# Rings of 14 tiles, the last clip's rows ahead of all outputs, and gelu kept in PSUM, in a mixture-of-experts kernel

**Profile.** How to read it: one execution, slowest core, us unless ns; L and a number is a source line. 1 busy time by engine, 2 the same in 40 slices (tenths; PEclk the granted TensorE clock), 3 DMA queues, 4 the chain that set the end, 5 groups by cost and what they waited for, 6 DMA issues and landing times.

```text
span 416.6 us, 9459 instructions
## 1 busy us (share of the span) xinstructions
PE 296.1 (71%) x2960; PEld 271.4 (65%) x2961; DVE 293.9 (71%) x555; ACT 189.9 (46%) x471; POOL 253.9 (61%) x228
## 2 busy tenths in 40 slices
PE   3759977786683550378346399999999999995262
PEld 3649966676673440268235398998989899894151
DVE  0298799999899939898142448787878878784293
ACT  2993365363444653246032236565655656563000
POOL 5000003787787877877777777777777777777000
PEclk9965597596595585599698979999999999999565
DMA  8950000111111151133221223333233222320898
GB/s 264 350 150 1 0 2 13 39 46 46 47 38 46 41 148 38 38 91 105 65 71 57 76 83 96 90 88 90 83 85 89 84 78 85 83 82 1 299 390 237
DMA packets 38916, 39.70 MB, mean 95 GB/s; under 512 B 6048, under 2 KB 31906, under 8 KB 38896
## 3 DMA queue, kind: packets, MB, share of 16 engines
q1 hardware_dynamic: 28624, 21.77, 18.4%
q0 software_dynamic: 7040, 13.10, 9.4%
q10 hardware_dynamic: 3232, 4.59, 3.5%
HBM read 22.08 MB, written 18.27 MB: 97 GB/s over the span
## 4 chain that ended last, share of the span: by engine, by line
PE 40%; DVE 27%; issue 10%; POOL 8%; ACT 5%; DMA 5%; SPq 1%; POOLq 1%; ACTq 0%; DVEq 0%
DVE pr L722 6%; PE ps L524 6%; PE ps L602 5%; PE ps L617 5%; PE ps L618 5%; PE ps L616 5%; PE ps L603 5%; PE ps L604 5%; POOL slot_rows L314 4%; POOL expert_rows L340 4%; PE ps L591 3%; ACT junk L388 2%; DMA w1hi<-expert_rows 2%; DVE xh L761 2%; SPq L289 1%
## 5 line engine op out<-in xcount | busy, mean ns | idle before, releaser
L314 POOL DMA_INDIRECT slot_rows<-rows,idx x98 | 122.9, 1254 | 91.2 <-DVE idx L812 61.7
L340 POOL DMA_INDIRECT expert_rows<-pr,xa x112 | 124.8, 1115 | 38.2 <-issue 32.9
L467 ACT ACTIVATE pr<-ps,zscale 128x1024 f32<-128x1024 f32 x58 | 64.6, 1113 | 96.8 <-PE ps L604 96.8
L616 PE MATMUL ps<-w2hi,pr 128*128 x448 | 79.4, 221 | 0.0
L617 PE MATMUL ps<-w2lo,pr 128*128 x448 | 79.3, 221 | 0.0
L618 PE MATMUL ps<-w2hi,pr 128*128 x448 | 79.3, 221 | 0.0
L916 DVE TENSOR_SCALAR pr<-pr,hscale 128x1024 f16<-128x1024 f32 x57 | 42.9, 753 | 46.9 <-PE ps L618 46.9
L918 DVE SCALAR_TENSOR_TENSOR pr<-pr,hscale 128x1024 f16<-128x1024 f32 x57 | 73.2, 1284 | 2.0
L602 PE MATMUL ps<-pr,w1hi 128*128 128x256 f16 x232 | 65.7, 283 | 0.2 <-DVE pr L912 0.2
L524 PE MATMUL ps<-ident,pr 98*128 98x98 f32 x336 | 59.4, 358 | 8.8 <-DVE pr L743 8.8
L603 PE MATMUL ps<-pr,w1hi 128*128 128x256 f16 x232 | 65.5, 283 | 0.0
(11 more groups left out here) (141 smaller groups left out, 415.8 us busy)
## 6 DMA issues: line engine op xcount, KB each, us to landing
xa<-slot_rows SPq DMA_DIRECT2D x59, 130.0 KB, 2.2
big<-expert_rows SPq DMA_DIRECT2D x9, 448.0 KB, 7.4
x_all<-in_x SPq DMA_DIRECT2D x3, 784.0 KB, 14.2
big<-in_L_ffn_W ACTq DMA_DIRECT2D x1, 2048.0 KB, 13.0
out<-x_all SPq DMA_DIRECT2D x4, 490.0 KB, 7.0
expert_rows<-pr,xa POOLq DMA_INDIRECT x112, 2.3
slot_rows<-rows,idx POOLq DMA_INDIRECT x98
out<-x_all SPq DMA_DIRECT2D x3, 392.0 KB, 9.1
```

The source lines that it names most:

```text
L314: nc.gpsimd.indirect_dma_start(slot_dram, bass.IndirectOffsetOnAxis(idx[b][:, j, q:q + 1], 0), rows[b][:, j, q, :], None).then_inc(s_sc[b] ...
L340: nc.gpsimd.indirect_dma_start(y_dram, bass.IndirectOffsetOnAxis(xg[r][:, u, C:C + 1].bitcast(U32), 0), ysb[r][:, u, :], None, bounds_chec ...
L467: nc.scalar.activation(hf[k].rearrange("p (u f) -> p u f", u=2), ps_h[k], ACT.Gelu, scale=zscale[:, 0:1]).then_inc(s_gelu, 1)
L616: nc.tensor.matmul(dst, hh, hi[c], start=(c == 0), stop=False)
```

**Old kernel.**

| | before |
|---|---|
| time, median of 3 runs (lowest, highest) | 418.0 us (417.45, 418.49) |
| the profiled execution: time, span | 418.51 us, 416.6 us |
| busy: TensorE matmul, VectorE, GpSimd, ScalarE | 71%, 71%, 61%, 46% of the span |
| gelu, 58 times | 1,113 ns each |
| split, first and second pass, 57 times | 753 and 1,284 ns each |
| copy of the turned tile on VectorE, 59 times | 418 ns each |
| output kept by ScalarE, 112 times | 364 ns each |
| indirect DMA of rows, 98 times; of outputs, 112 times | 1,254 and 1,115 ns each |

**Computes.**

```python
x = x + conv(_ln_c(x), W_weight)        # softmax-weighted taps over time, 4 heads, 5 taps
t = _to_tokens(x)                       # 6272 x 128
t = t + ffn(_ln_t(t), Wr, W1, W2)
x = _from_tokens(t, x)

def _moe_forward(x, Wr, W1, W2):        # E = 8 experts, F = 512, TOP_K = 2
    xf = x.reshape(-1, d)
    probs = jax.nn.softmax(xf @ Wr, axis=-1)
    w, idx = jax.lax.top_k(probs, TOP_K)
    gates = jnp.zeros((n, e), xf.dtype).at[jnp.arange(n)[:, None], idx].add(w)
    def body(acc, expert):
        w1, w2, g = expert
        h = jax.nn.gelu(xf @ w1, approximate=False)
        return (acc + g[:, None] * (h @ w2), None)
    out, _ = jax.lax.scan(body, jnp.zeros_like(xf), (W1, W2, gates.T))
```

**Modification.**

- The rings of loaded tiles and of kept outputs have 14 cells instead of 8, so the loop over 56 tiles has 4 laps of 14 instead of 7 of 8. Nine of the cells lie where the loaded tiles lay before, and five in the other buffer of convolved pixels, whose loads wait for the last clip's products. The ring of turned tiles has 7 cells instead of 4.
- The number of tiles that are loaded ahead of the last clip's rows goes from 16 to 14, none of which waits for an output.
- GpSimd writes all 26 rows of the last clip first, and then the outputs. Before, from the eleventh row on, one tile's output came after every three rows, six in all.
- Gelu writes its result back into its PSUM bank instead of SBUF, and both passes of the split read it there. TensorE's next `up` into that bank waits for the split instead of for gelu.
- The turned tile is copied by ScalarE, ahead of gelu, instead of by VectorE behind the split; ScalarE's wait for the split is gone. VectorE builds the late table before its first split.

```diff
--- before.py
+++ after.py
@@ -30,7 +30,9 @@
 MT, SUB = 256, 2
 REGION = TOK + MT
 SLOT_TILES = 2 * TOK // MT + E - 1
-UN = 8
+UN = 14
+IN0 = 9
+TURNED = 7
 ITERS = SLOT_TILES // UN
 AHEAD = 3
 NTAB = SLOT_TILES + AHEAD
@@ -44,7 +46,7 @@
 WDOWN_BITS = 16
 WDOWN = 2.0 ** -WDOWN_BITS
 XSCALE = 256.0
-EARLY = 2 * UN
+EARLY = UN
 FIRST = 2 * P2 * J0 * (CLIPS - 2)
 assert J0 * P2 * CLIPS <= TOK and HALVES * JH == JALL
 assert SLOT_TILES % UN == 0
@@ -187,12 +189,12 @@
         def cells(room, at, n, count):
             return [room[:, at + r * n:at + (r + 1) * n] for r in range(count)]
 
-        xg = [a.rearrange("p (s w) -> p s w", s=SUB) for a in cells(xa_all[0], 0, SUB * ROW, UN)]
-        hf = cells(pr, 0, FC * MT, 2)
-        hhi = [a.bitcast(F16) for a in cells(pr, 2 * FC * MT, FC * MT // 2, 2)]
-        hlo = [a.bitcast(F16) for a in cells(pr, 3 * FC * MT, FC * MT // 2, 2)]
-        xT = [a.bitcast(F16) for a in cells(pr, 4 * FC * MT, MT, 4)]
-        ysb = [a.rearrange("p (s c) -> p s c", s=SUB) for a in cells(pr, 5 * FC * MT, SUB * C, UN)]
+        xg = [a.rearrange("p (s w) -> p s w", s=SUB) for a in (
+            cells(xa_all[0], 0, SUB * ROW, IN0) + cells(xa_all[1], 0, SUB * ROW, UN - IN0))]
+        hhi = [a.bitcast(F16) for a in cells(pr, 0, FC * MT // 2, 2)]
+        hlo = [a.bitcast(F16) for a in cells(pr, FC * MT, FC * MT // 2, 2)]
+        xT = [a.bitcast(F16) for a in cells(pr, 2 * FC * MT, MT, TURNED)]
+        ysb = [a.rearrange("p (s c) -> p s c", s=SUB) for a in cells(pr, 2 * FC * MT + TURNED * MT, SUB * C, UN)]
 
 
         YB = JH * C
@@ -257,6 +259,8 @@
             for b in range(2):
                 sp.wait_ge(s_sc[b], 16 + 16 * 2 * JN[b])
             for r in range(UN):
+                if r == IN0:
+                    sp.wait_ge(s_pr, 3 * CLIPS)
                 load(r, r, 0)
 
             sp.wait_ge(s_tab, 5)
@@ -264,16 +268,12 @@
             for e in range(E):
                 r0 = sp.value_load(table[0:1, 2 * NTAB + e:2 * NTAB + e + 1], min_val=0, max_val=E * REGION - MT)
                 sp.dma_start(slot_dram[ds(r0, MT), :].rearrange("(s p) w -> p s w", s=SUB), pad[:]).then_inc(s_padw, 16)
-            with sp.Fori(1, EARLY // UN) as it:
-                for r in range(UN):
-                    load(it * UN + r, r, it)
-
             for s in s_ysc:
                 sp.wait_ge(s, 16)
             sp.wait_ge(s_padw, 16 * E)
             for b in range(2):
                 sp.wait_ge(s_sc[b], 16 + 16 * 2 * (JN[b] + JN[b + 2]))
-            with sp.Fori(EARLY // UN, ITERS) as it:
+            with sp.Fori(1, ITERS) as it:
                 for r in range(UN):
                     load(it * UN + r, r, it)
             for r in range(AHEAD):
@@ -342,16 +342,8 @@
                         None, bounds_check=2 * TOK - 1, oob_is_err=False).then_inc(s_ysc[r], 16)
 
 
-            lead, per = 10, 3
-            i = 0
-            for k, (q, j) in enumerate([(q, j) for q in range(2) for j in range(J2)]):
-                if j == 0:
-                    choice(CLIPS - 1, q)
-                if k >= lead and (k - lead) % per == 0:
-                    combine(i, i)
-                    i += 1
-                dispatch(1, j, q)
-            for r in range(i, UN):
+            clip(CLIPS - 1, 1)
+            for r in range(UN):
                 combine(r, r)
             with pool.Fori(1, ITERS) as it:
                 for r in range(UN):
@@ -462,17 +454,22 @@
                     for k, (wf, hi) in enumerate(((w1f, w1hi), (w2f, w2hi))):
                         nc.scalar.activation(hi[:], wf, ACT.Copy, scale=wscale[:, k:k + 1]).then_inc(s_whi, 1)
 
+            def keep_turned(i, r):
+                act.wait_ge(s_T, i + 1)
+                nc.scalar.copy(xT[r % TURNED], ps_t[r % 2]).then_inc(s_xTc, 1)
+
             def gelu(i, k):
                 act.wait_ge(s_F1, i + 1)
-                nc.scalar.activation(hf[k].rearrange("p (u f) -> p u f", u=2), ps_h[k], ACT.Gelu,
-                                     scale=zscale[:, 0:1]).then_inc(s_gelu, 1)
-
+                nc.scalar.activation(ps_h[k], ps_h[k], ACT.Gelu, scale=zscale[:, 0:1]).then_inc(s_gelu, 1)
+
+            keep_turned(0, 0)
             for i in range(2):
+                keep_turned(i + 1, i + 1)
                 gelu(i, i)
             with act.Fori(0, ITERS) as it:
                 for r in range(UN):
                     i = it * UN + r
-                    act.wait_ge(s_split, i + 1)
+                    keep_turned(i + AHEAD, r + AHEAD)
                     gelu(i + 2, r % 2)
                     act.wait_ge(s_F2, i + 3)
                     act.wait_ge(s_ysc[r], it * (SUB * 16) + 16)
@@ -598,14 +595,13 @@
                     hi = w1hi[:, ds(w + c * C, C)]
                     lo = w1lo[:, ds(w + c * C, C)]
                     dst = ps_h[r % 2][:, c // 2, (c % 2) * MT:(c % 2 + 1) * MT]
-                    xhi, xlo = xT[r % 4][:, 0:MT], xT[r % 4][:, MT:2 * MT]
+                    xhi, xlo = xT[r % TURNED][:, 0:MT], xT[r % TURNED][:, MT:2 * MT]
                     nc.tensor.matmul(dst, hi, xhi, start=True, stop=False)
                     nc.tensor.matmul(dst, hi, xlo, start=False, stop=False)
                     ins = nc.tensor.matmul(dst, lo, xhi, start=False, stop=True)
                 ins.then_inc(s_F1, 1)
 
             def down(i, r, w):
-                pe.wait_ge(s_split, i + 1)
                 pe.wait_ge(s_ye, i + 1)
                 hi = [w2hi[:, ds(w + c * C, C)] for c in range(FC)]
                 lo = [w2lo[:, ds(w + c * C, C)] for c in range(FC)]
@@ -635,13 +631,15 @@
                     i = it * UN + r
                     pe.wait_ge(s_xTc, i + 2)
                     turn(i + AHEAD, r + AHEAD, it)
-                    pe.wait_ge(s_gelu, i + 1)
+                    pe.wait_ge(s_split, i + 1)
                     up(i + 2, r + 2, w[r + 2])
                     down(i, r, w[r])
 
 
             pe.wait_ge(s_ye, 2 + SLOT_TILES)
             pe.wait_ge(s_gelu, SLOT_TILES + 2)
+            pe.wait_ge(s_split, SLOT_TILES + 1)
+            pe.wait_ge(s_xTc, SLOT_TILES + AHEAD)
             for h in range(HALVES):
                 pe.wait_ge(s_ys, h + 1)
                 if h >= 4:
@@ -907,29 +905,21 @@
             weight_rest(1, w2f, w2hi, w2lo)
 
 
-            def keep_turned(i, r):
-                dve.wait_ge(s_T, i + 1)
-                nc.vector.tensor_copy(xT[r % 4], ps_t[r % 2]).then_inc(s_xTc, 1)
-
             def split(i, k):
                 dve.wait_ge(s_gelu, i + 1)
-                TS(hhi[k], hf[k], hscale[:, 0:1], None, ALU.mult).then_inc(s_hh, 1)
+                hi, lo = (a[k].rearrange("p (u f) -> p u f", u=2) for a in (hhi, hlo))
+                TS(hi, ps_h[k], hscale[:, 0:1], None, ALU.mult).then_inc(s_hh, 1)
                 dve.wait_ge(s_hh, i + 1)
-                STT(out=hlo[k], in0=hf[k], scalar=hscale[:, 0:1], in1=hhi[k],
+                STT(out=lo, in0=ps_h[k], scalar=hscale[:, 0:1], in1=hi,
                     op0=ALU.mult, op1=ALU.subtract).then_inc(s_split, 1)
 
-            for i in range(AHEAD):
-                if i == 2:
-                    late_table()
-                keep_turned(i, i)
+            late_table()
             split(0, 0)
             with dve.Fori(0, ITERS) as it:
                 for r in range(UN):
                     i = it * UN + r
                     dve.wait_ge(s_F2, i + 2)
                     split(i + 1, (r + 1) % 2)
-                    dve.wait_ge(s_F1, i + 1)
-                    keep_turned(i + AHEAD, r + AHEAD)
 
 
             def sums(h):
```

**Predicted.** Bound first by GpSimd, then TensorE: rows end 219.5, tile 11 kept at about 230, plus 126 and 5 gives 361 against 380; GpSimd ends at about 365 against 383. So 418 - 18 = 400 us, range 394 to 411.

**Outcome.** Faster: a run takes 3.5% less time than it did.

| | before | after |
|---|---|---|
| time, median | 418.25 us | 403.41 us |
| ratio, 95% interval | | 0.965, 0.960 to 0.970 |
| profiled execution: span | 416.6 us | 401.5 us |
| ScalarE keeps tile 4, 10, 11, 55 at | 196.81, 245.27, 248.31, 380.29 us | 196.95, 214.29, 226.31, 365.21 us |

The times of tiles are the starts of ScalarE's output copies, the first being tile 0; they show that the whole difference of the spans, 15.1 us, stands in the last line: 380.29 - 365.21.

What follows compares the result with a forecast made beforehand.

Steps and rivals of the forecast that it cites:

- the stretching of the issues: GpSimd's output issues: 1.25 us beside VectorE's first pass of the split, 0.96 to 1.0 alone; the pass from PSUM no longer stretches them.
- an issue alone: GpSimd's output issue with no first pass of VectorE's split beside it, taken as 0.96 to 1.0 us.
- the split at an estimated 2.6 us: VectorE's split per tile grows from 2.03 us to an estimated 2.6, below 2.87, and should not bind.
- The rival in which TensorE, now waiting for the split, slows to 3.5 us a tile: Split from PSUM takes over 3.2 us, 44 tiles take 154, the kernel 424 us; chance of a slower kernel 0.03.
- the 5 us of lap starts: TensorE's three lap starts after the pause, about 5 us together, added to 126 us for 44 tiles.
- 16 rows left at 198.7 us: GpSimd's remaining last-clip rows take 16 x 1.3 = 21 us, ending at about 219.5; TensorE goes on some 6 us later.
- 361 us predicted for the last kept tile: TensorE's path: tile 11 kept at about 230, 44 tiles 126 us, three lap starts about 5; 380 before.
- The GpSimd bound of 365: Second bound, by outputs: 56 tiles of two issues at 2.6 us, 146 behind 219.5, end at about 365, against 383.

**Why the prediction was right, and which terms were off.**

The prediction said 400 us, range 394 to 411, from 418. The kernel took 403.4 us, a gain of 14.8 us where 18 were forecast.

**What made the gain.** Before the change TensorE starved from 197 to 245 us: each further tile's load waited for an output that stood behind rows of the last clip on GpSimd, and six tiles took 48.5 us where 17 would do. With 14 cells and all rows first, one pause of 12 us between two kept tiles is left, and tile 11 is kept at 226.3 us instead of 248.3. This is the main cause, and both halves are needed. All rows first with 8 cells took 419.5 us against 417.5 of the kernel before on the same chip. With gelu's result in PSUM and the turned tile on ScalarE, the old rings and order took 413.3 us, 14 cells in the old order 417.3, and 14 cells with all rows first 403.4: the longer ring by itself costs 4 us, as from tile 11 on its lap starts make the tiles take 138.9 us instead of 132.6, and with the new order it gains 10. Without gelu in PSUM, ring and order together took 411.3, a gain of 6. GpSimd has the same 138 issues for the last clip and all outputs in either order; what counts is that every tile from the fifteenth on waits for all rows, so twelve output issues ahead of the last row delay them all (row end 231.4 us against 214.9), while without the longer ring TensorE stops six tiles earlier.

**The place of gelu's result.** The prediction took it that VectorE's first pass, read from PSUM, no longer stretches GpSimd's issues. That was right, and it is the second cause: with gelu and split back in SBUF, and all else as after, the kernel took 411.3 us, so beside the new ring and order this part carries 8 of the 15 us. In the old rings and order, gelu in PSUM and the copy on ScalarE gained 4.2 (413.3 against 417.5), so ring with order and these two moves give 6 and 4 us one by one and 14 together. An output issue averages 972 ns with the split reading PSUM and 1,107 with the split reading SBUF. GpSimd had room for this to matter because two issues with their pauses took 2.87 us (1.25 + 1.02 + 2 x 0.30), TensorE's very time for a tile; it could never catch up. After the change it needs 2.55 and waits for ScalarE 8.4 us in all between 180 and 370 us. It is a trade: VectorE's pass got slower (753 to 1,284 ns) and the kernel faster.

The prediction had this too narrow in one place: it laid the stretching of the issues on the first pass alone. The second pass of a split from SBUF stretches an issue just as much. With gelu in SBUF an issue took about 0.96 us and the time that was left of the running pass, of either one, less some 0.1: 1.25 us with 0.41 left of the first pass, 1.37 with 0.53 left, 1.73 with 0.90 left of the second, 1.02 with 0.18 left. A pass that starts behind the issue does nothing to it: the row that the prediction read as an issue alone, 0.96 us at 235.87 in the kernel before, has a first pass beside it from 235.88 on:

```profile
235.88 0.75 DVE L916 TENSOR_SCALAR pr<-pr,hscale 128x1024 f16<-128x1024 f32 x1 [2.27 <-PE ps L618]
```

In the kernel after every issue between 186 and 380 us took 0.95 to 0.99 us, whichever pass ran.

From f32 in SBUF the first pass runs in 753 ns, from PSUM in 1,284. The Trainium skill, page "SBUF — State Buffer", section "Who interferes with whom", says that `tensor_scalar` can run in a mode that holds the port pair which VectorE shares with GpSimd, and page "VectorE: DVE Perf Modes", section "Why PSUM operands drop a tier", that a PSUM operand rules that mode out, leaving f32 at the base rate. The trace agrees with both, by the durations just given: an issue that starts within the first pass is held up for nearly all that is left of the pass, 0.3 of 0.4 us in most cases, and not for its whole 0.75 us. The lock itself is not seen in it.

**The bound.** Predicted: TensorE stays at 2.87 us a tile, and the split at an estimated 2.6 us stays below it. Measured: 2.87, and 2 x 1.284 = 2.57. The rival in which TensorE, now waiting for the split, slows to 3.5 us a tile did not come about; its single wait for the split's second pass is 1.0 us. The 424 us named for that rival are 230 + 154 us and the stages behind; they leave out the 5 us of lap starts that the forecast itself counts.

**Terms that were off.** Two, of opposite sign.
- TensorE was to go on at about 226 us and the tile after the pause be kept at 230; measured 221.3 and 226.3, 3.7 us early. The term was 16 rows left at 198.7 us, but by then GpSimd's issues for the rows already ran at 1.26 us with their pause instead of up to 1.56, and at 198.8 us 13 of the 26 were left, not 16. The prediction applied the faster issue only from 198.7 us on. So the last row ended at 214.9 us and not at 219.5.
- Three lap starts were put at about 5 us together; the only figure behind it is the 0.8 us stop of a lap of 8, which would give 2.5. Measured: 138.9 us from the tile kept at 226.31 to the last, minus 44 x 2.873 = 126.4, is 12.5 us. The stops were 3.95, 0.98 and 3.71 us, 8.6 together. Behind each of the two long ones the granted clock was 0.50 for 3.4 us, which at half the pace is an estimated 1.7 us more each, so that a long lap start costs 5.6 us. The prediction has no term for that. The stops are TensorE's read of 16 table entries: 4.11, 1.16 and 3.89 us. Laps of 14 tiles start reading 56, 112 and 168 bytes into the table, laps of 8 always at a multiple of 32. With the table moved by 8 bytes and nothing else changed, the reads of the laps took 4.70, 1.16, 4.22 and 1.24 us, and the kernel 398.9 us instead of 403.4. So the start's place decides, and every long read of the two kernels starts 8 bytes off a multiple of 16. With the table moved, 4.3 us less passed between tile 11 and the last, which the shorter stops (2.5) and one stretch less at the low clock (an estimated 1.7) make up. The first guess, that the jump back over a long loop makes the stop, fell: with TensorE's loop in two laps of 28 tiles the read in mid-lap still took 4.05 us, and the kernel 406.5.

The sum: 361 us predicted for the last kept tile, less 3.7, plus 12.5 - 5 = 7.5, is 364.8; measured 365.2. The two errors partly cancel, which was luck: the time missed by 3.4 us, where the lap starts alone would have put it off by 7.5. The GpSimd bound of 365 was 368.9 at the last issue's end, as it then followed TensorE.

**Open.** The ring of 14 with neither the new order nor the two moves between engines was not run, and the move of the turned tile's copy to ScalarE was not measured apart from gelu's place. Whether the read's cost hangs on 16 bytes, on the count of entries or on where the buffer lies was not taken further than these eight reads. Of the 4.5 us that the moved table gave, 3.6 show up at the last kept tile; the cause of the rest, behind it, is open.

**What to carry to other kernels.**

When a ring's refill waits for an issue queue that also has other work, lengthen the ring and put first in the queue what most tiles wait for; test the two together, since neither gave anything here without the other. An engine's slower pass can pay if it frees a neighbour whose time for a tile equals the bound's. When a loop's unroll changes, look again at each per-lap read from a table in SBUF: its start decided between 1.1 and 4 us, and a stop of 4 us on TensorE cost 5.6 with the lower clock behind it.

**What the runs showed of the hardware.**

- A read of 16 entries of 4 bytes from SBUF into TensorE's registers took 1.1 to 1.24 us when it started at 0, 112, 64 or 176 bytes, and 3.9 to 4.7 us at 56, 168, 8 or 120 bytes (counted in the table's buffer).
- An indirect DMA issue of GpSimd took 0.95 to 0.99 us beside either pass of a split from PSUM. Beside a split from f32 in SBUF it took 0.96 us and the time left of the pass that ran at its start, less some 0.1: 1.25 us with 0.41 left of the first pass, 1.73 with 0.90 left of the second. A pass that started 0.01 us behind the issue left it at 0.96.
- After stops of 3.95 and 3.71 us TensorE's granted clock was 0.50 for 3.4 us; after a stop of 0.98 us it stayed at 1.00.
- Jumping back over a TensorE loop body of 28 tiles stopped it for 4.7 us with a table read of 1.1 us; over 14 tiles with a read of 1.16 us it stopped for 0.98.
